# Wider sequence stores, sequence loads ordered by (row, tap), an earlier centre-tap step, and stores of y issued from ScalarE

## The diff under test

`s_spill` is laid out so that the two float16 parts of a row lie side by side, and has 48 rows instead of 34 (14 rows carry zeros), so that the projected sequence is stored with two DMAs a tile instead of four. The load of `s4` walks (row, tap) instead of (tap, row), and the weights are laid out to suit. In SyncE's step the load of `s4` comes first. The two stores of y are issued by ScalarE at the end of its step instead of by SyncE. In phase A the three small operations on the centre taps of the next channel come ahead of VectorE's first eviction. Left out below: the sizes of two constants, the input list and its counts.

```diff
--- before.py
+++ after.py
@@ -33,7 +33,8 @@
 DM, DI, DS, DC = 32, 64, 64, 4
 LP = L + 8
 PAD = DC - 1
-NS = DM + 2
+ND = DM + 2
+NS = 48
 SHIFTS = [(1, 0), (-1, 0), (0, 1), (0, -1), (0, 0)]
 EDGES = ((-8, 2, 0, 120, 0, 2), (-12, 2, 0, 116, 1, 1), (8, 3, 7, 120, 3, 2), (12, 3, 11, 116, 3, 1))
@@ -135,9 +136,9 @@
         s4_c = s4_d[:, 0:B * L].rearrange("c (p q) -> c p q", p=P)
         s4_t = s4_d[:, 0:B * L].rearrange("c (r m b w) -> b c r m w", r=RES, m=MB, b=B)
         e_d = nc.dram_tensor("edge_spill", (C, P * B * NE), F32, kind="Internal").ap()
-        s_t = nc.dram_tensor("s_spill", (2, B, NS, LP), F16, kind="Internal").ap()
-
-        s_win = [bass.AP(s_t.tensor, h * B * NS * LP, [[NS * LP, B], [1, DC], [LP, DM], [1, LP - DC]]) for h in range(2)]
+        s_t = nc.dram_tensor("s_spill", (B, NS, 2, LP), F16, kind="Internal").ap()
+
+        s_win = bass.AP(s_t.tensor, 0, [[NS * 2 * LP, B], [2 * LP, DM], [1, DC], [LP, 2], [1, LP - DC]])
         bank = [ctx.enter_context(nc.psum_tensor(f"bank{k}", [P, T], F32)) for k in range(3)]
@@ -199,7 +200,9 @@
         dwb = sb("dwb", [P, 1])
         fcdt = sb("fcdt", [P, NS])
         fcT = sb("fcT", [DM, C])
-        inw = sb("inw", [P, 2, 257])
+        inw = sb("inw", [P, 2, 256])
+        dtw = sb("dtw", [DM, 2])
+        now = sb("now_w", [P, 2, DI])
         cw = sb("cw", [P, 2, 192])
         wtok = sb("wtok", [P, 2, P])
         wbc = sb("wbc", [P, 2, P])
...
@@ -459,7 +462,7 @@
             with nc.allow_non_contiguous_dma(reason="three zeros per row"):
                 for first, end in ((0, PAD), (PAD + L, LP)):
                     for h in range(2):
-                        sp.dma_start(s_t[h, :, :, first:end].rearrange("b r l -> r b l"),
+                        sp.dma_start(s_t[:, :, h, first:end].rearrange("b r l -> r b l"),
                                      zeros[:, 0:(end - first) * B].rearrange("r (b l) -> r b l", b=B)).then_inc(padded, 16)
             def load_channel(ch):
@@ -524,15 +527,11 @@
                 sp.sem_inc(passed, 1)
                 for d, first in enumerate((g.i * T, g.i * -T + ((NT - 1) * T + PAD))):
                     for h in range(2):
-                        sp.dma_start(s4[g.slot][d][:, h, :], s_win[h][g.b, :, :, bass.ds(first, T)]).then_inc(s4_loaded[g.slot], 16)
-
-            def store_y(g):
-                sp.wait_ge(ynT_done, g.count())
-                sp.sem_inc(passed, 1)
-                sp.dma_start(y_d[g.b, 0:DI, bass.ds(g.i * T, T)], ynT[g.slot][0:DI, :]).then_inc(y_stored[g.slot], 16)
-                sp.dma_start(y_d[g.b, DI:P, bass.ds(g.i * -T + (NT - 1) * T, T)], ynT[g.slot][DI:P, :]).then_inc(y_stored[g.slot], 16)
+                        sp.dma_start(s4[g.slot][d][:, h, :], s_win[g.b, :, :, h, bass.ds(first, T)]).then_inc(s4_loaded[g.slot], 16)
             def step(t, g):
+                if g and not (g.known and g.c > NT - 3):
+                    load_s4(g.back(-2))
                 u = t and t.on(1)
                 if u:
                     sp.wait_ge(x1_done, u.count())
@@ -540,8 +539,6 @@
                     sp.dma_start(x1_d[u.b, :, bass.ds(u.i * T, T)], x1[u.slot][:]).then_inc(x1_stored[u.slot], 16)
                 if t and (not t.known or t.c < NT):
                     load_y(t.next(1))
-                if g and not (g.known and g.c > NT - 3):
-                    load_s4(g.back(-2))
                 u = t and t.on(4)
                 if u:
                     sp.wait_ge(s_done, u.count())
@@ -549,25 +546,22 @@
                     sp.wait_ge(sl_done, u.count())
                     sp.sem_inc(passed, 1)
                     for k in range(2):
-                        for h in range(2):
-                            sp.dma_start(s_t[h, u.b, :, bass.ds(u.i * T + (PAD + k * T // 2), T // 2)], s_sb[u.slot][k * DS:k * DS + NS, h, :]).then_inc(s_stored[u.slot], 16)
+                        sp.dma_start(s_t[u.b, :, :, bass.ds(u.i * T + (PAD + k * T // 2), T // 2)], s_sb[u.slot][k * DS:k * DS + NS, :, :]).then_inc(s_stored[u.slot], 16)
                 if g and not t and not (g.known and g.c > NT - 3):
                     sp.wait_ge(o3_done, g.v * (2 * (B - 1)) + (g.c + 1) * (B - 1))
                     sp.sem_inc(passed, 1)
                     load_past(g.back(-2))
-                if g and g.on(1):
-                    store_y(g.on(1))
             def after(b):
                 for k in range(2):
-                    sp.wait_ge(s_stored[k], b * (32 * NT) + (32 * NT + DCREDIT))
+                    sp.wait_ge(s_stored[k], b * (16 * NT) + (16 * NT + DCREDIT))
                     sp.sem_inc(passed, 1)
                 sp.wait_ge(dtT_done, b + 1)
                 sp.sem_inc(passed, 1)
                 sp.wait_ge(padded, 64)
                 for h in range(2):
-                    sp.dma_start(dtc_h[:, h], s_t[h, b, DM:NS, PAD:PAD + L].rearrange("r (c t) -> c r t", t=P)).then_inc(dt_loaded, 16)
+                    sp.dma_start(dtc_h[:, h], s_t[b, DM:ND, h, PAD:PAD + L].rearrange("r (c t) -> c r t", t=P)).then_inc(dt_loaded, 16)
                 for c in range(2):
                     load_s4(Tile(b, b * NT, 0, c))
...
@@ -807,7 +801,7 @@
                 u = t.on(4)
                 if u:
                     act.wait_ge(fc_done, u.count())
-                    act.wait_ge(s_stored[u.slot], u.back(2).dma(4))
+                    act.wait_ge(s_stored[u.slot], u.back(2).dma(2))
                     act.activation(s_sb[u.slot][:, 0, :], misc_bank[0:DS + NS, 0:T // 2], ACT.Copy).then_inc(s_done, 1)
             def inputs(g, part):
@@ -840,6 +834,12 @@
                 act.wait_ge(yt_done, g.count())
                 act.wait_ge(y_stored[g.slot], g.back(2).dma(2))
                 act.activation(ynT[g.slot][:], bank[7][:], ACT.Copy).then_inc(ynT_done, 1)
+
+            def store_y(g):
+                act.wait_ge(ynT_done, g.count())
+                act.sem_inc(passed, 1)
+                act.dma_start(y_d[g.b, 0:DI, bass.ds(g.i * T, T)], ynT[g.slot][0:DI, :]).then_inc(y_stored[g.slot], 16)
+                act.dma_start(y_d[g.b, DI:P, bass.ds(g.i * -T + (NT - 1) * T, T)], ynT[g.slot][DI:P, :]).then_inc(y_stored[g.slot], 16)
             def step(t, g):
                 z = g and g.on(1)
@@ -860,6 +860,8 @@
                     late(t)
                     borders(t)
                     begin_block_conv(t)
+                if z:
+                    store_y(z)
             def after(b):
                 pa, pv = b * PRE_A, b * PRE_V
...
@@ -918,8 +920,8 @@
                     link(dve.tensor_copy(upto[d][k * CH:(k + 1) * CH, :], mask[k * CH:(k + 1) * CH, k * CH:(k + 1) * CH]))
                 link(dve.tensor_scalar(neg[d][:], upto[d][:].unsqueeze(1).to_broadcast([P, M, CH]), -1.0, 1e30, ALU.add, ALU.mult))
             dve.tensor_tensor(wtok[:, :, 0:DI], inw[:, :, 64:128], cw[:, :, 0:64], ALU.mult).then_inc(vprep, 1)
-            dve.tensor_copy(wtok[P - DM:P, 0, DI:P], inw[P - DM:P, 0, 0:DI]).then_inc(vprep, 1)
-            dve.tensor_copy(wtok[0:DM, 1, DI:P], inw[0:DM, 1, 0:DI]).then_inc(vprep, 1)
+            dve.tensor_copy(wtok[:, :, DI:P], now[:]).then_inc(vprep, 1)
+            dve.memset(fcdt[:, ND:NS], 0.0).then_inc(vprep, 1)
             dve.tensor_tensor(wbc[:], inw[:, :, 128:256], cw[:, :, 64:192], ALU.mult).then_inc(vprep, 1)
             n_v[0] += 4
             dve.wait_ge(vprep, n_v[0])
@@ -943,7 +945,7 @@
             dve.wait_ge(aprep, 3)
             dve.sem_inc(ready, 1)
-            def split(ch):
+            def centre_taps(ch):
                 mid = COFF.index(0) * TG
                 dve.wait_ge(ta_loaded[ch.slot], ch.dma())
@@ -953,6 +955,9 @@
                 dve.wait_ge(ta_added, ch.count(3, 2))
                 centre = traw[ch.slot][:, mid:mid + TG].rearrange("p (s m) -> p s m", m=MB)
                 dve.tensor_tensor(centre, centre, mid_t[:], ALU.add).then_inc(ta_added, 1)
+
+            def split(ch):
+
                 dve.wait_ge(xa_loaded[ch.slot], ch.dma())
                 dve.wait_ge(xh_done, ch.count())
                 dve.wait_ge(rows_done, ch.back(2).count())
@@ -978,12 +983,15 @@
             def finish(ch, after):
+                if after:
+                    centre_taps(after)
                 evict(ch, 0)
                 if after:
                     split(after)
                 evict(ch, 1)
                 evict_edges(ch)
+            centre_taps(Chan(0, 0))
             split(Chan(0, 0))
             with dve.Fori(0, C // 2 - 1) as v:
                 for k in range(2):
...
@@ -1563,6 +1571,9 @@
     taps = np.stack([m["mam_conv_w"][0].T, m["mam_conv_w"][1].T[::-1]], 1)
     bands, mid_mask = toeplitz(c0["conv_w1"].reshape(5, C), c0["conv_w2"].reshape(5, C, 3, 3), c0["conv_w3"].reshape(5, C, 3, 3))
+    w_in = m["mam_in_w"].transpose(1, 0, 2)
+    now = np.zeros((DM, DC, 2, DI), np.float32)
+    now[:, DC - 1, 0], now[:, 0, 1] = w_in[:, 0, 0:DI], w_in[:, 1, 0:DI]
     arrays = {
         "x": g["x"],
```

(18 more changed lines are left out.)

## The program it belongs to

```python
y = conv(s, w1, b1, dil=1) + conv(s, w2, b2, dil=8) + conv(s, w3, b3, dil=12)
x = conv(y, w4, b4) + x
o = silu(dwconv3x3(einsum('bihw,io->bohw', x, lin1_w) + lin1_b) + dw_b)
s = einsum('bcl,cd->bld', o, fc_in_w)                       # 32 values a pixel
y1 = mamba2(s, 0);  y2 = flip(mamba2(flip(s), 1))
o = batchnorm((y1 + y2) @ fc_out_w)
out = sigmoid(einsum('bihw,io->bohw', o, conv4_w) + conv4_b) * x + x

def mamba2(u, k):
    z, xBC, dt = split(u @ W_in)                            # 64, 64 + 64 + 64, 1
    xs, Bm, Cm = silu(causal_dwconv1d(xBC, taps=4))
    dt = softplus(dt + dt_bias)
    h_t = exp(dt * A) * h_(t-1) + dt * xs * Bm              # scan over 16384 pixels
    y = Cm . h + D * xs;  y = rmsnorm(y * silu(z)) * norm_w
    return y @ W_out
```

## Baseline

| | |
|---|---|
| time, median of 3 runs | 7550.6 us (7550.34 to 7553.59) |
| the profiled execution | 7558.56 us, span 7556.8 us |
| busy: TensorE, VectorE, ScalarE, GpSimd | 5980.2 (79%), 5028.2 (67%), 3591.4 (48%), 2773.3 (37%) us |
| PE busy tenths, 40 slices | 7888888886668868886886886886888688799666 |
| DVE busy tenths, 40 slices | 3444444443559878886886986888789689666433 |
| DMA busy tenths, 40 slices | 6666666766645545554554554555555456455799 |
| share of the chain that ended last | SPq 32%, PE 15%, issue 10%, DMA 9%, DVE 8% |

### One profiled run, no edit

The page is one execution under the profiler, slowest core; times in us unless marked ns, Lnnn a source line. Parts: engine busy times, 40 slices in busy tenths (PEclk is TensorE's granted clock), DMA queues, the critical chain, the costliest instruction groups (busy, mean ns, idle before and its releaser), DMA issues.

```text
span 7556.8 us, 244251 instructions
## 1 busy us (share of the span) xinstructions
PE 5980.2 (79%) x89252; PEld 3275.1 (43%) x89252; DVE 5028.2 (67%) x8970; ACT 3591.4 (48%) x5626; POOL 2773.3 (37%) x3353
## 2 busy tenths in 40 slices
PE   7888888886668868886886886886888688799666
PEld 3333333333235535544553553554555355455322
DVE  3444444443559878886886986888789689666433
ACT  3444444442335545554554554554555455344355
POOL 0000000000126646654664664664566466355100
PEclk9999999998879989998998998998999899899888
DMA  6666666766645545554554554555555456455799
GB/s 228 262 260 264 264 262 262 264 261 215 170 119 152 149 126 142 149 153 116 149 154 113 150 152 109 158 154 129 141 149 155 114 150 155 138 175 172 285 426 415
DMA packets 818380, 1428.39 MB, mean 189 GB/s; under 512 B 87384, under 2 KB 517176, under 8 KB 759480
## 3 DMA queue, kind: packets, MB, share of 16 engines
q1 hardware_dynamic: 817976, 1423.42, 60.3%
HBM read 865.31 MB, written 557.85 MB: 188 GB/s over the span
## 4 chain that ended last, share of the span: by engine, by line
SPq 32%; PE 15%; issue 10%; DMA 9%; DVE 8%; ACT 1%; POOL 1%; DVEq 0%; POOLq 0%; ACTq 0%
SPq L527 13%; SPq L553 6%; DMA result<-arena 3%; SPq L514 2%; SPq L519 2%; DMA arena<-s_spill 2%; PE bank L1352 2%; DVE arena L1108 2%; SPq L516 2%; PE bank L1361 2%; DMA arena<-in_x 2%; DMA arena<-y_spill 1%; SPq L532 1%; SPq L533 1%; DVE arena L1025 1%
## 5 line engine op out<-in xcount | busy, mean ns | idle before, releaser
L1025 DVE SCALAR_TENSOR_TENSOR arena<-arena,dww 128x512 f32<-128x512 f32 x1792 | 1747.7, 1026 | 36.7 <-ACT arena L796 36.7
L1254 PE MATMUL bank<-arena 32*128 32x512 f16 x15360 | 967.5, 402 | 298.2 <-ACT arena L756 277.3
L969 DVE TENSOR_SCALAR arena<-bank 128x512 f32<-128x512 f32 x512 | 329.9, 686 | 1025.8 <-PE bank L1254 1025.8
L804 ACT ACTIVATE arena<-arena,dwb 128x512 f32<-128x512 f32 x256 | 184.8, 722 | 1357.4 <-DVE arena L1030 1357.4
L1254 PEld LDWEIGHTS bank<-arena 32*128 32x128 f16 x15360 | 395.5, 97 | 866.1 <-ACT arena L756 340.3
L696 POOL TENSOR_TENSOR arena<-arena 128x512 f32<-128x512 f32 x256 | 401.4, 1568 | 968.0 <-DVE arena L1120 968.0
L1352 PE MATMUL bank<-arena,wbc_h 128*64 128x512 f16 x3072 | 471.2, 450 | 313.7 <-DMA arena<-s_spill 275.2
L1108 DVE SCALAR_TENSOR_TENSOR arena<-arena,bank 128x64 f32<-128x64 f32 x2048 | 573.8, 280 | 151.9 <-PE bank L1401 86.8
L704 POOL TENSOR_TENSOR rs<-ssq,minus_half 128x8 f32<-128x8 f32 x256 | 496.2, 1938 | 438.8 <-DVE ssq L1134 438.8
L656 POOL MEMSET arena<- 128x780 f32 x2 | 1.5, 748 | 1777.0 <-SPq L508 1777.0
L756 ACT ACTIVATE arena<-bank 128x512 f32<-128x512 f32 x512 | 275.5, 589 | 546.6 <-PE bank L1254 546.6
(11 more groups left out here) (224 smaller groups left out, 12636.3 us busy)
## 6 DMA issues: line engine op xcount, KB each, us to landing
stack_spill<-arena SPq DMA_DIRECT2D x256, 1024.0 KB, 4.0
arena<-stack_spill SPq DMA_DIRECT2D x257, 512.0 KB
arena<-s_spill SPq DMA_DIRECT2D x1024, 128.0 KB
arena<-stack_spill SPq DMA_DIRECT2D x514, 192.0 KB
arena<-y_spill SPq DMA_DIRECT2D x72, 1024.0 KB, 9.7
arena<-center_spill SPq DMA_DIRECT2D x257, 256.0 KB
arena<-in_x SPq DMA_DIRECT2D x257, 256.0 KB
arena<-in_x_planes SPq DMA_DIRECT2D x128, 512.0 KB, 4.1
```

The costliest lines, as they stand in the source:

```text
L1025: dve.scalar_tensor_tensor(rows(acc_odd) if j == 7 else sum_j, block_source(u, j), dww[:, j:j + 1], sum_j, ALU.mult, ALU.add).then_inc(dw_ ...
L1254: ins = mm(bank[r][:], tw[g, j * TG:j * TG + 4 * MB], xx[g, bs, XB + COFF[j]:XB + COFF[j] + W], start=n == 0, stop=n == len(work) - 1)
```

## Measured

Change in run time: -8.1%.

| | before | after |
|---|---|---|
| time, median of 4 runs | 7551.0 us | 6939.5 us (6933.8 to 6946.4) |
| span of the profiled execution | 7556.8 us | 6935.3 us |
| phase A ends (last matmul of L1254, L1262 after) | 1774.7 us | 1401.3 us |
| first image (first L1305 to first L1352) | 411.6 us | 419.7 us |
| seven images with both kinds of work (to the first L1441) | 4329.4 us | 4073.4 us |

The ratio is 0.919, 95% interval 0.9174 to 0.9206. The spans differ by 621.5 us: 373.4 us come from phase A, 256.0 us from the stage with both kinds of work, and the first image gives 8.1 us back. Nothing else moved.

What follows compares the result with a forecast made beforehand. The prediction took TensorE's standstill for ScalarE to limit phase A and SyncE's queue to limit the seven images with both kinds of work: 7551 - 255 - 200 - 20 = 7076, rounded to 7075 us, range 6930 to 7280 us.

Steps and rivals of the forecast that it cites:

- both main mechanisms: Phase A: earlier centre taps end TensorE's standstill, 2.18 us a channel; seven images: SyncE's queue, 17.5 us a step, gets relieved.
- a third term: First image: lighter stores of the sequence should gain some 20 us.
- Phase A, forecast 255 us: Phase A: nearly all of TensorE's 2.18 us standstill goes, about 2.0 us x 128 channels = 255 us.
- The seven images with both kinds of work, forecast 200 us: Stage with both kinds of work: step falls to 16.6 us, 0.9 us less, x 224 steps = 200 us.
- the idle time left to VectorE: Seven images: VectorE, busy 15.7 us a step, keeps its idle time and so sets the step at 16.6 us.
- 15% to 20% of the queue's time: SyncE's queue, seven images: dropping two stores of the sequence and both of y removes 15% to 20% of it.
- The stores of y on ScalarE, forecast as partly hidden: Seven images: ScalarE issues two DMAs ahead of its squares, 0.6 to 0.8 us each, partly hidden.
- the wait that the forecast named: Seven images: VectorE's row sum waits for ScalarE's squares, which come after two DMA issues of 0.6 to 0.8 us each.

## Review

### Why the prediction was right, and where its terms were too small

The time was forecast as 7075 us (6930 to 7280) and is 6939.5 us, 10 us inside the range's lower end. The main cause of the gain is phase A, 373 of 612 us: the centre taps of the next channel come before VectorE's eviction, and TensorE no longer stands still for ScalarE once a channel. The direction and both main mechanisms held. Both terms were too small, phase A's by 118 us, the other by 56 us, and a third term, of 20 us for the first image, was not there at all.

**Phase A, forecast 255 us, measured 373 us: the main cause of the gain.** The step was that VectorE added the centre taps of the next channel only after an eviction, that ScalarE waited 2.54 us for them, and that TensorE then waited 2.18 us for ScalarE's evictions. Moved ahead, they should save about 2.0 us in each of 128 channels. With this edit alone the kernel before went from 7644.3 to 7269.6 us (ratio 0.9508, 0.9492 to 0.9524), and phase A's end from 1775 to 1403 us. So the mechanism is shown. The size was off because the forecast counted the standstill and not what it did to the clock. TensorE's group of these matmuls, in the kernel before and then in the kernel after (busy us, mean ns of one, idle us before them and who ended it):

```profile
L1254 PE MATMUL bank<-arena 32*128 32x512 f16 x15360 | 967.5, 402 | 298.2 <-ACT arena L756 277.3
```

```profile
L1262 PE MATMUL bank<-arena 32*128 32x512 f16 x15360 | 880.6, 375 | 19.4 <-DVE arena L966 10.0
```

The waiting for ScalarE was 277 us, 22 us more than the 255 forecast. Beyond that, TensorE took 1458 us for all matmuls of phase A before and 1363 us after, 95 us less. 277 + 95 = 372 us, the measured gain. The mean granted clock there was 0.95 before: with two levels, 1.2 and 2.4 GHz, a tenth of the stage's 1744 us ran at the lower one. After the change none did.

An added copy on ScalarE in the kernel after told waiting and clock apart. With TensorE standing still 0.5 to 0.7 us a channel, phase A lengthened by 81 us, 73 of them the standstill, at clock 1.00. With 1.9 to 2.1 us, the clock fell to 0.96 and the same matmuls took 74 us more on top of 253 us of waiting. The Trainium skill's page "TensorE: Matmul & The Clock Gate", section "Part 1: The HAM clock gate", says that the array runs at either of the two rates by how busy it has lately been. By that, removing a regular standstill can give more than its length. These runs agree for standstills of 1.9 us and more, 95 us here, and for those of 0.5 to 0.7 us the clock did not move.

**The seven images with both kinds of work, forecast 200 us, measured 256 us.** The step was that SyncE's queue was the whole chain, so that a step lasted as long as its issues, 17.5 us, and that afterwards VectorE would set it at 16.6 us. That held for most steps: SyncE waited some 440 of the stage's 4329 us before, for x1 in 39 of 224 steps. Leaving out the six passages from one image to the next, a step took 17.26 us on average before and 16.16 us after, 1.1 us less instead of 0.9. In the kernel after, SyncE waits for work in every step, 5.0 us each, VectorE is busy 97.55 of 100 us in a full stretch, and steps take 15.8 and 16.6 us in turn, with some of 18.1 us. The term that was mis-sized is the idle time left to VectorE: forecast as 0.9 us a step, it is 0.4 us in that stretch. TensorE's busy time in this stage fell too, from 3450 to 3363 us, with the clock at 0.91 before and 0.94 after; no run parts that from the rest.

Which part relieved the queue was not settled by the argument of the prediction, which added the parts up. They don't add: putting back the loads' walk, the 34-row stores or the stores of y, one at a time, changed the kernel by +34, +40 and -32 us of 6940, the first two no larger than what a session can do: the kernel before took 7644 us in the session of these three and 7551 us in the first. The two DMA shapes alone, with every issue kept on SyncE, gave the whole gain of the stage (4052.6 us against 4084.0 with the whole change, and 4329.4 and 4399.1 in two traces without either). Fewer issues and the loads of s4 asked for first, with both old shapes, gave most of it, 204 us (4125.2 us). With the old order as well, and only the number of issues reduced, the stage took 4238.6 us, 91 us less than before, and SyncE had to wait for x1 in 88 steps instead of all 224. So the shapes alone are enough, and fewer issues are nearly enough only with the order; what remains after the first remedy is the limit of VectorE, which the second cannot move. The order alone, and each shape alone on the old queue, were not tried.

The prediction took the issues dropped for 15% to 20% of the queue's time. That holds only if the others keep their length, and they did not. Summed over the stage, SyncE spent 2810 us issuing DMAs before, 2766 us with only the number reduced, 2178 us with the number reduced and the loads of s4 asked for first, 1925 us with the shapes alone, and 1684 us with the whole change. A load of s4 of the same shape took SyncE 1.54 us on average when it came right behind the loads of the next tile and 1.02 us when it came first in the step, with the number reduced in both. In the old order and number the shapes brought it from 1.35 us (1.41 in the second trace) to 0.59 us, for the same bytes. So the length of an issue goes by its shape and by its place in the step. The Trainium skill's page "DMA: Bandwidth & Descriptors", section "Why a DMA increments its semaphore by 16 and not by 1", says that a DMA is spread over the largest number of engines up to 16 that divides the slowest dimension of both sides. By that rule, 4 taps give 4 engines and 32 rows 16, 34 rows give 2 and 48 rows 16. The issues are shorter where it gives more engines; no row here shows the engines of one DMA, so that the engines are the reason is not shown.

**The stores of y on ScalarE, forecast as partly hidden, cost more than they gave.** In the full steps ScalarE issues each while a copy of 0.7 us runs, but they are hidden only in part. In 177 of the 224 steps the table load behind them started late, 0.6 us on average and 110 us in all. With the stores issued by SyncE no such wait is seen. In one of the long steps:

```profile
2066.88 0.49 ACTq L841 DMA_DIRECT2D y_spill<-arena  x1
2067.24 0.70 ACT L790 ACTIVATE arena<-arena,dww 128x512 f32<-128x512 f32 x1
2067.61 0.80 ACTq L842 DMA_DIRECT2D y_spill<-arena  x1
2069.01 1.28 ACT L826 ACT_TABLE_LOAD   x1 [1.07 <-issue]
...
2074.03 0.69 DVE L1140 TENSOR_REDUCE ssq<-arena 128x8 f32<-128x512 f32 x1 [0.68 <-ACT arena L831]
```

The last row is VectorE's row sum, late because ScalarE's squares (L831) come behind that table load. This is the wait that the forecast named. In the steps at the start of an image, without such a copy, they stand in the open for 1.5 us:

```profile
3032.05 1.28 ACT L826 ACT_TABLE_LOAD   x1 [1.50 <-issue]
```

With the stores back on SyncE alone the kernel took 6907.7 us (6905.3 to 6914.1), 32 us less than the whole change. Of its 217 steps within images 1 took 17.5 to 19 us, against 21 with the whole change and none with the shapes alone, where SyncE issues them too. At about 1.7 us over the 16.4 us that such a step takes otherwise, 20 of them make some 34 us, an estimate from these rows that fits the 32 us. The row sum accounts for 0.7 of the 1.7 us in the step shown; why only some steps lose it all was not settled.

**The first image, forecast 20 us less, took 8 us more.** The lighter stores of the sequence were to help it. TensorE's longest wait there is for the loads of x, 89.6 us before and 90.2 us after, and the stores do not shorten it. Outside that slower session the stage took 411.6 to 412.5 us in the three kernels with 34-row stores, and 416.7 to 419.7 us in the four runs with 48 rows, so the heavier stores may cost 5 to 8 us. In the slower session it took 420 to 425 us with either (420.3 us with the 34-row stores alone put back), so that this is not shown.

### What to carry to other kernels

- A regular standstill of TensorE may cost more than its length: compare the busy time of the same matmuls with and without it, and add the difference to the waiting. It was 95 us on 277 us at 2.2 us a channel, and no clock was lost at 0.5 to 0.7 us.
- When one queue is the whole chain, several remedies may each give most of the gain, as two did here, and their sum is bounded by the next engine's busy time. Look at that engine for the new length of a step, try the remedies alone, and keep the cheapest: here two DMA shapes, beside the earlier centre taps of phase A, were enough, and moving two stores to a busy engine cost 32 us.
- Read what a DMA costs its issuer from its issue rows, and not from the number of DMAs: the same bytes took 1.54, 1.02 or 0.59 us an issue by the shape and by the place in the step.

### What was not expected of the hardware

Standstills of 0.5 to 0.7 us in every 11.4 us channel left the granted clock at 1.00, while 1.9 to 2.2 us in each brought it to 0.95 or 0.96. And the kernel before varied between sessions, from 7551 to 7644 us. No trace of it was taken in the slow one, but the kernel with phase A's order alone mended shows where: the same code took 4399.1 us against 4329.4 us in the stage where SyncE's queue is the limit and 425.2 against 411.6 us in the first image, while the last image took 500.0 against 500.3 us.
